# Cross-attention block: seven pieces of score maxima around the score groups, and another order of the dense stage and the first expert groups

### What is the reference?

```python
B, N, M, C, H, d = 32, 56, 1500, 128, 8, 16       # FF = 512; 4 layers of 4 experts, the best 2 are used
# attention block, on layernorm(x)
qh, kh, vh = heads(y @ wq.T + bq), heads(ctx @ wk.T + bk), heads(ctx @ wv.T + bv)
a = softmax(einsum('bhnd,bhmd->bhnm', qh, kh) / sqrt(d))
y = ln(y + merge(einsum('bhnm,bhmd->bhnd', a, vh)) @ wo.T + bo)
y = ln(y + relu(y @ l1.T + b1) @ l2.T + b2)       # the dense stage
x = x + tanh(g_xattn) * y
# expert block, on z = layernorm(x), 4 times
vals, idx = top_k(softmax(z @ router), 2); vals = vals / vals.sum()
z = sum over the two chosen experts of vals * (z + gelu(ln(z) @ w1[e]) @ w2[e])
x = x + tanh(g_ffn) * z
```

### Which lines change?

The six pairs of maxima of 500 columns become seven pairs for each item but the first. The strips 0 and 1 take their 1,500 columns in pieces of 330, 330, 510 and 330, the strips 2 and 3 in three of 500. A piece on strips 0 and 1 stands in front of each score group and a piece on strips 2 and 3 behind it; the piece of 510 stands alone between the weighted sums and the last value tiles. The key groups change banks, and ScalarE copies all keys after the last exponentials. In the dense stage and in the first four expert groups the order of the work changes on all engines; GpSimd splits 2, 2 and 4 weight pieces in the groups 1 to 3 where it split 3, 3 and 2.

```diff
 
             return v[:, b, :] if is_int(b) else v[:, bass.ds(b, 1), :].rearrange("p o w -> p (o w)")
-        K_BANKS, V_BANKS, SHIFT_BANK = (7, 7, 6), (7, 7, 7), 5
-        M_BANKS = (5, 6) * 6
-        MAXES = STRIPS * GROUPS
-        PAIRS = MAXES // 2
+        V_BANKS, SHIFT_BANK, MAX_BANK = (7, 7, 7), 5, 5
+
+        def key_banks(b):
+
+            return (7, 7, 6) if b < 2 else (7, 6, 7)
+
+
+        def max_pieces(b):
+
+            if b == 0:
+                return [(st, r, r * KW, (r + 1) * KW) for r in range(GROUPS) for st in (0, 2)]
+            return [(0, 0, 0, 330), (2, 0, 0, 500), (0, 1, 330, 660), (2, 1, 500, 1000),
+                    (0, 3, 990, 1500), (0, 2, 660, 990), (2, 2, 1000, 1500)]
+
+        def pieces_until(b):
+
+            return 0 if b == 0 else len(max_pieces(0)) + (b - 1) * len(max_pieces(1))
...
             scale(LN_OUTER, 0)
             scale(LN_THREE, 1)
             first_routing(0)
+            scale(LN_THREE, 2)
             scale(LN_OUTER, 1)
-            scale(LN_THREE, 2)
+            scale(LN_THREE, 3)
+            gaps(0)
+            weigh_experts(0, 0)
             first_routing(1)
             scale(LN_OUTER, 2)
-            gaps(0)
-            scale(LN_THREE, 3)
-            weigh_experts(0, 0)
             first_routing(2)
             gaps(1)
             scale(LN_OUTER, 3)
...
                 f, r = follower(l, g), settled(l, g)
                 if l == 0 and g == 0:
                     return
-                if l == 0 and g == 1:
-                    cuts = 0, 1, 3
-                elif l == 0:
-                    cuts = (3, 4, 6) if g == 2 else (6, 7, 8)
+                if l == 0:
+                    cuts = (None, (0, 0, 2), (2, 2, 4), (4, 5, 8))[g]
                 else:
                     cuts = 2 * g, 2 * g + 1, 2 * g + 2
-                first = l == 0 and g == 2
-                if r is not None and not first:
+                if r is not None:
                     gaps(r[0])
                 if f is not None:
                     normalise_e(f[0], f[1], lambda i: y_grp[0:TP, i, :])
                     TS(y_tm[0:TP, chunk(f[2]), :], y_grp[0:TP], ones32[0:TP, 0:1], 1.0, mul, mul).then_inc(y_saved, 1)
-                if first:
-                    gaps(r[0])
...
                 probabilities(b, 0, par)
                 if b:
                     copy_sums(b - 1)
+                if b < B - 1:
+                    value_copy(b + 1, 1 - par, 0, 1)
                 if part == 1:
                     tokens_copy(c, ASK_BANK)
                 if part == 3:
                     second_gained(c, ASK_BANK)
-                if b < B - 1:
-                    value_copy(b + 1, 1 - par, 0, 1)
                 probabilities(b, 1, 1 - par)
                 if b == B - 1:
                     dense_hidden(0, 0)
                     if part == 2:
                         second_norm(c)
                     value_copy(b + 1, 1 - par, 2, 3)
-                if b < B - 2:
-                    key_copy(b + 2, par, 0, 1)
                 probabilities(b, 2, par)
                 if b < B - 2:
-                    key_copy(b + 2, par, 1, GROUPS)
+                    key_copy(b + 2, par)
...
+            step(V.memset(part_max[:], -3.0e38))
...
             def maximum(b, j):
-                dve.wait_ge(max_mm, b * MAXES + (2 * j + 2))
-                r, st = divmod(2 * j, STRIPS)
-                V.tensor_reduce(out=part_max[0:PAIR, st:st + 2, r], in_=psum[0:PAIR, 5:7, 0:KW], axis=AX.X, op=ALU.max).then_inc(max_read, 1)
+                st, slot, k0, k1 = max_pieces(b)[j]
+                dve.wait_ge(max_mm, 2 * (pieces_until(b) + j + 1))
+                V.tensor_reduce(out=part_max[0:PAIR, st:st + 2, slot], in_=psum[0:PAIR, MAX_BANK:MAX_BANK + 2, 0:k1 - k0],
+                                axis=AX.X, op=ALU.max).then_inc(max_read, 1)
...
-            output_bias(0)
-            output_bias(1)
+            for l in range(LAYERS):
+                output_bias(l)
...
-            def maximum(b, par, k):
-
-                r, st = divmod(k, STRIPS)
-                rows = slice(st * SR, (st + 1) * SR)
-                if k == 0:
+            def maxima(b, par, j):
+
+                st, slot, k0, k1 = max_pieces(b)[j]
+                if j:
+                    pe.wait_ge(max_read, pieces_until(b) + j)
+                else:
                     pe.wait_ge(q16_done, b + 1)
-                if st == 0:
-                    pe.wait_ge(k16_done, b * GROUPS + (r + 1))
-                mm(bank[M_BANKS[k]][0:PAIR, 0:KW], q16[par][rows, :], k16[par][rows, r * KW:(r + 1) * KW]).then_inc(max_mm, 1)
+                pe.wait_ge(k16_done, b * GROUPS + (k1 + KW - 1) // KW)
+                for i in range(2):
+                    rows = slice((st + i) * SR, (st + i + 1) * SR)
+                    mm(bank[MAX_BANK + i][0:PAIR, 0:k1 - k0], q16[par][rows, :], k16[par][rows, k0:k1]).then_inc(max_mm, 1)
...
             def sequence(b, par):
                 more, keys = not is_int(b, B - 1), not (is_int(b) and b >= B - 2)
-                def maxima(k):
-
-                    if k == 0:
-                        pe.wait_ge(k_done, b * GROUPS + 2 * GROUPS)
-                    else:
-                        pe.wait_ge(max_read, (b + 1) * PAIRS + k // 2)
-                    maximum(b + 1, 1 - par, k)
-                    maximum(b + 1, 1 - par, k + 1)
-
+                def next_maxima(j):
+
+                    if j == 0:
+                        pe.wait_ge(k_done, (b + 1) * GROUPS + (2 if b else GROUPS))
+                    maxima(b + 1, 1 - par, j)
+
+                c, part = asked(b)
+                if more and b:
+                    pe.wait_ge(shift_ready, b + 1)
+                    next_maxima(0)
                 scores(b, par, 0)
                 if more:
-                    maxima(0)
-                if not is_int(b, 0):
+                    next_maxima(1 if b else 0)
+                if b:
                     weighted(b - 1, 1 - par, 2, 1 - par)
                 if more:
+                    pe.wait_ge(k_done, (b + 2) * GROUPS)
                     value_tiles(b + 1, 1 - par, 0, 0, 2)
-                    maxima(2)
-                    c, part = asked(b)
+                    if not b:
+                        next_maxima(1)
+                    value_tiles(b + 1, 1 - par, 0, 2, 4)
                     if part == 0:
                         pe.wait_ge(o_copied, b)
                         project(c, ASK_BANK)
                     if part == 3:
                         pe.wait_ge(o_copied, b)
                         asked_features(c, ASK_BANK)
-                    value_tiles(b + 1, 1 - par, 0, 2, 4)
+                    next_maxima(2)
                 else:
                     dense_rows(0, 0)
                 scores(b, par, 1)
                 if more:
-                    maxima(4)
+                    next_maxima(3)
                     pe.wait_ge(v_done, b * GROUPS + (GROUPS + 1))
                     value_tiles(b + 1, 1 - par, 1)
-                    c, part = asked(b)
                     if part == 0:
                         pe.wait_ge(ca_added, c + 1)
                     if part == 1:
                         pe.wait_ge(ca_copied, c + 1)
                     if part == 3:
                         pe.wait_ge(x2_tr_evac, c + 1)
-                weighted(b, par, 0, par, 0, 2)
-                if more:
-                    maxima(6)
-                weighted(b, par, 0, par, 2, 4)
+                weighted(b, par, 0, par)
                 if not more:
                     dense_rows(0, 1)
                 if more:
+                    next_maxima(4)
                     pe.wait_ge(v_done, b * GROUPS + (GROUPS + 2))
                     value_tiles(b + 1, 1 - par, 2)
-                    maxima(8)
+                    next_maxima(5)
                 scores(b, par, 2)
+                if more:
+                    next_maxima(6)
                 if keys:
                     pe.wait_ge(v_done, b * GROUPS + 2 * GROUPS)
                     key_rows(b + 2, par, 0)
-                if more:
-                    maxima(10)
                 weighted(b, par, 1, 1 - par)
                 if not more:
                     dense_rows(0, 2)
                 if keys:
-                    pe.wait_ge(k_done, b * GROUPS + (2 * GROUPS + 1))
+                    pe.wait_ge(max_read, pieces_until(b + 2))
                     key_rows(b + 2, par, 1)
                 if more:
                     spread_shift(b + 1)
                 if keys:
+                    pe.wait_ge(k_done, b * GROUPS + (2 * GROUPS + 1))
                     key_rows(b + 2, par, 2)
...
             dense_rows(3, 3)
-            transposes_e(0, 0)
             dense_tokens(2)
             dense_out(3)
+            transposes_e(0, 0)
+            dense_tokens(3)
             logits(0, 0, 0)
-            dense_tokens(3)
...
                 for e in range(EXPERTS):
                     hidden(l, g, e)
```

(103 more changed lines are left out.)

### What did one profiled run look like?

How to read it: one execution, slowest core, us unless ns; L and a number is a source line. 1 busy time by engine, 2 the same in 40 slices (tenths; PEclk the granted TensorE clock), 3 DMA queues, 4 the chain that set the end, 5 groups by cost and what they waited for, 6 DMA issues and landing times.

```text
span 890.9 us, 36778 instructions
## 1 busy us (share of the span) xinstructions
PE 851.5 (96%) x16188; PEld 629.7 (71%) x16188; DVE 642.0 (72%) x1383; ACT 590.3 (66%) x984; POOL 584.1 (66%) x878
## 2 busy tenths in 40 slices
PE   4899999999999999999999789979999999999997
PEld 3566776777777677777676457858787878788876
DVE  6656666666666666666665578878988988898775
ACT  3656666566665676656665568757677767777775
POOL 7656665665756757657577567898887888786100
PEclk9999999999999999999999999989999999999999
DMA  8112112112122121121102000010101010000000
GB/s 302 35 38 72 45 66 72 48 63 71 40 73 72 39 73 40 71 73 38 38 4 97 1 1 2 2 37 19 43 2 49 6 44 3 1 1 1 13 11 22
DMA packets 10359, 38.44 MB, mean 43 GB/s; under 512 B 1112, under 2 KB 4824, under 8 KB 9184
## 3 DMA queue, kind: packets, MB, share of 16 engines
q1 hardware_dynamic: 9776, 35.39, 11.9%
q10 hardware_dynamic: 432, 0.81, 0.3%
HBM read 35.28 MB, written 0.92 MB: 41 GB/s over the span
## 4 chain that ended last, share of the span: by engine, by line
PE 77%; DVE 12%; POOL 6%; ACT 2%; issue 2%; DMA 1%; SPq 0%; POOLq 0%; DVEq 0%; ACTq 0%
PE psum L1291 65%; PE psum L1398 7%; DVE part_max L951 4%; PE psum L1375 3%; DVE q_region L1192 2%; DMA t<-in_ctx_t 1%; POOL z_grp L554 1%; DVE y_tm L1212 1%; DVE neg L958 1%; PE psum L1646 1%; DVE neg_max L956 1%; POOL w_raw L477 1%; ACT z_tm L653 1%; POOL ln_shift L403 1%; POOL e_scale L547 0%
## 5 line engine op out<-in xcount | busy, mean ns | idle before, releaser
L951 DVE TENSOR_REDUCE part_max<-psum 112x2 f32<-112x1000 f32 x192 | 230.4, 1200 | 132.2 <-PE psum L1291 132.2
L854 ACT ACTIVATE q_region<-psum,b_fold 128x448 f32<-128x448 f32 x256 | 157.5, 640 | 70.3 <-PE psum L1291 61.5
L1192 DVE TENSOR_TENSOR q_region<-q_region 128x448 f16<-128x448 f32 x256 | 167.9, 693 | 45.6 <-ACT q_region L849 44.3
L422 POOL TENSOR_TENSOR q_region<-q_region,ones 128x500 f16<-128x500 f32 x96 | 97.9, 1021 | 145.2 <-ACT q_region L666 145.2
L733 ACT ACTIVATE q_region<-psum 125x1792 f32<-125x1792 f32 x96 | 159.7, 1663 | 46.9 <-PE psum L1291 46.9
L1291 PE MATMUL psum<-q_region 128*112 128x128 f16 (+2 forms) x1920 | 168.4, 246 | 0.0
L1291 PEld LDWEIGHTS psum<-q_region 128*112 128x112 f16 (+1 forms) x1920 | 128.3, 124 | 31.4 <-issue 0.8
L849 ACT CAST q_region<-q_region 128x448 f16<-128x448 f32 x256 | 139.3, 575 | 0.0
L1291 PEld LDWEIGHTS psum<-q,q_region 32*125 32x125 f32 x3072 | 105.3, 184 | 0.2
L1291 PE MATMUL psum<-q,q_region 32*125 32x112 f32 x3072 | 104.6, 268 | 0.0
L1398 PE MATMUL psum<-q_region 125*32 125x56 f32 x6144 | 102.4, 215 | 0.0
(11 more groups left out here) (185 smaller groups left out, 1626.5 us busy)
## 6 DMA issues: line engine op xcount, KB each, us to landing
t<-in_ctx_t SPq DMA_DIRECT2D x32, 750.0 KB, 4.3
w_raw<-in_w SPq DMA_DIRECT2D x8, 1024.0 KB, 5.2
x_tm<-in_x SPq DMA_DIRECT2D x4, 224.0 KB, 6.6
out<-x_tm SPq DMA_DIRECT2D x4, 224.0 KB, 2.5
squares_s<-in_squares ACTq DMA_DIRECT2D x1, 576.0 KB, 5.0
dense_s<-in_dense SPq DMA_DIRECT2D x1, 512.0 KB, 10.9
rows_s<-in_rows ACTq DMA_DIRECT2D x1, 201.0 KB, 7.0
b_raw<-in_b SPq DMA_DIRECT2D x8, 2.0 KB
```

Source lines behind the costliest of these rows:

```text
L422: T(k16[par][:, keys], k32[par][:, keys], ones32[:, 0:1].to_broadcast([P, KW]), mul).then_inc(k16_done, 1)
L854: nc.scalar.activation(h32[par][:, q, :], bank[q][:, 0:CW], ACT.Gelu, scale=1.0 / WS, bias=b1_fold[l % 2][:, k:k + 1]).then_inc(gelu_done, 1)
L951: V.tensor_reduce(out=part_max[0:PAIR, st:st + 2, r], in_=psum[0:PAIR, 5:7, 0:KW], axis=AX.X, op=ALU.max).then_inc(max_read, 1)
L1192: V.tensor_tensor(h_lo[par][:, q, :], h32[par][:, q, :], h_hi[par][:, q, :], sub).then_inc(hlo_done, 1)
```

### What were the times without the change?

| | |
|---|---|
| median of 3 runs | 892.69 us (891.02 to 896.7) |
| profiled execution: time, span | 892.69 us, 890.9 us |
| TensorE matmul busy | 851.5 us (96%) |
| VectorE, ScalarE, GpSimd busy | 642.0, 590.3, 584.1 us |
| chain that ended last: TensorE, VectorE, GpSimd | 77%, 12%, 6% |
| VectorE's 192 reads of the maxima (line 951) | 230.4 us, 1,200 ns each |

### What was expected?

The prediction took TensorE to bound the attention. From 892.7 us it subtracted 9 us for the attention and 6 us for the expert groups, giving 878 us; it predicted 877 us, 80% between 863 and 888.

### Faster or slower?

New time over old: 1.0109, so slower.

The changed kernel took 902.37 us (899.46 to 903.41) where the kernel before took 891.86 us in the same comparison: ratio 1.0109, 95% interval 1.0074 to 1.0143, slower by about 10 us. The forecast was 877 us, faster.

What follows compares the result with a forecast made beforehand.

Steps and rivals of the forecast that it cites:

- TensorE's order bounds the attention, so a shorter order shortens it.: Attention: TensorE's instructions follow almost without a gap, so only shortening its own order counts; six pairs cost 1.8 us per item.
- A couple of pieces around a score group costs one price, 0.30 us.: Score groups: front and rear pairs delay different strips, together 0.30 us; all pairs then cost 1.2 us per item, 0.6 less.
- Couples led by 330 columns do not wait.: Score groups: TensorE should not wait for VectorE's read of a 330-column front pair, as that read is a third shorter.
- The lone piece waits about 0.5 us.: Behind the 510-column pair: only 0.86 us of value tiles plus its own 0.3, so TensorE waits some 0.5 us.
- The first piece ahead of the scores waits for the half-precision keys.: Item start: this wait and the lone pair cost 1.2 us per item against 0.7 saved; 902 us, slower chance 0.06.
- Net 0.3 us less per item.: Attention: savings less the lone pair's wait give about 0.3 us per item, 9 us over 31 items.
- 6 us back in the dense stage and the expert groups.: First expert groups: of TensorE's 9.5 us waiting for the router's tokens, 6 us return through GpSimd's lighter load and reordering.

### Why was the prediction wrong?

The main cause of the slowdown is that TensorE waits for VectorE's reads of the maxima. The largest wait stands behind the piece that stands alone. The new maxima put a piece of 510 columns where only about 0.9 us of other matmuls stand behind it, and VectorE's read of it lasts 1.22 us, so TensorE stood still for 0.51 us in nearly every item. With that read cut to 64 of the 510 columns, and TensorE's work unchanged, the kernel took 887.16 us instead of 902.37. The forecast of 877 us had this wait in its sum. What it had at nothing is a second wait for the same engine, at the pieces around the score groups: 0.55 us per item.

- **TensorE's order bounds the attention, so a shorter order shortens it.** Only half right. It bounded the kernel before, whose waits for the maxima were 0.3 us in the attention. The change made its order shorter and its waits longer: TensorE's busy time fell from 851.5 to 844.4 us while the program grew by 10.
- **A couple of pieces around a score group costs one price, 0.30 us.** Right for TensorE's matmuls: with the reads of the front pieces cut to 64 columns, a score group with its couple took 1.43 us, and scores alone take 1.10. The Trainium skill ("TensorE: Matmul & The Clock Gate", section "Part 3: Packing small matmuls — row/col tiling") states that small matmuls placed on different tiles of 32 rows and columns run concurrently in the array. The 0.33 us for two pieces agree with it.
- **Couples led by 330 columns do not wait.** This is the step that failed. The turn from one piece to the next was known for 500 columns: 0.48 us from issue to the start of the read, 1.20 us of read, 0.06 us until the next piece, 1.74 us in all. For 330 columns the prediction only said that the read is a third shorter, and did not set the whole turn against the time of the scores. It is 0.41 + 0.85 + 0.06 = 1.32 us, against 1.13 us that TensorE needs. So every couple was set by VectorE: the rear piece came 0.04 to 0.19 us late, and the work behind it 0.09 to 0.23 us, 0.55 us per item. With the reads of the front pieces cut to 64 columns the kernel took 893.85 us. The read has a fixed part: 0.85 us for 660 elements a row and 1.22 us for 1,020 leave an estimate of 0.17 us at no elements. The Trainium skill ("VectorE: DVE Perf Modes", section "The TRN2 errata — SBUF-src ops pay a fixed extra latency per instruction") gives 120 cycles plus one per element at 0.96 GHz for a source in PSUM, an estimate of 0.81 us for 660 elements; the trace has 0.85.
- **The lone piece waits about 0.5 us.** Right: 0.51 us. It was in the sum, but it was weighed against a gain that the reads did not let through.
- **The first piece ahead of the scores waits for the half-precision keys.** I named this as the way to slower, at 902 us. That the time agrees is luck: with the lone piece this wait was to turn 0.7 us saved into 0.5 lost, and it was small. The piece stood idle for 0.16 us, and it starts 0.25 us after GpSimd's copy of the queries, which comes behind the half-precision keys. When the front reads were shortened the wait grew to 0.39 us.
- **Net 0.3 us less per item.** Its own terms, 0.7 us saved and 0.5 waited, give 0.2; the measured item is 0.41 us longer (13.37 to 13.78). The saving on TensorE was there: with the front reads shortened, the item without its two idle times is 13.45 - 0.51 - 0.39 = 12.55 us, an estimate, 0.8 below the kernel before. The lone piece's 0.51, the couples' 0.55 and the first piece's 0.16 us outweigh it.
- **6 us back in the dense stage and the expert groups.** Right in size. That order alone, with the old maxima, took 886.18 us against 892.72, 6.5 us less, and the waits for the router's tokens fell from 9.5 to 5.1 us. Whether GpSimd's one weight piece less or the rest of the new order did this was not separated.

The two parts thus make the result: 6.5 us gained by the dense order, some 16 us lost by the maxima. With the lone piece between the halves of the weighted sums and nothing left out, the whole change took 893.94 us: about half of the new maxima's loss was the place of that one piece. No run took both waits away at once.

The dense order gave less inside the changed kernel: 408.1 us from the last exponentials to the end, where it took 404.0 us with the old maxima. TensorE's rows behind the attention show where most of this lies, first with the old maxima, then in the changed kernel:

```profile
488.18 0.65 PE L1313 MATMUL psum<-ident,f_t 128*112 128x128 f32 x4 [0.68 <-DVE f_t L1036]
...
489.42 1.67 PE L1291 MATMUL psum<-qo,squares_s 128*128 128x448 f32 x4
```

```profile
503.65 0.65 PE L1326 MATMUL psum<-ident,f_t 128*112 128x128 f32 x4 [2.01 <-DVE f_t L1049]
...
505.01 3.19 PE L1304 MATMUL psum<-qo,squares_s 128*128 128x448 f32 x4
```

TensorE waits 2.01 us instead of 0.68 for `f_t` from VectorE, which comes to it 1.3 us later after the last exponentials, behind its work on the expert biases. After this wait the granted clock of TensorE was 0.58 from 504.14 to 507.90 us, so for most of it at 1.2 and not 2.4 GHz, and the same four matmuls took 3.19 us instead of 1.67. Together this is 2.9 of the 4.1 us; the rest stays open, and no run separated it.

### What carries over to other kernels?

Where one engine writes a buffer and another must empty it before the next write, the distance between two writes has a floor: issue to start of the read, the read, and the signal back. Work that out for every neighbouring pair of the new order and set it against the work that stands between the two, before any gain from overlap is counted. If a freed engine moves forward, look for the next producer it will meet: three shorter reads freed 0.55 us per item and brought 0.33, as the wait for the queries grew by 0.23.

### What did the runs show of the hardware?

Two pieces, each on two of the four strips of 32 rows, one in front of score matmuls on all four strips and one behind them, cost little more than one: 1.43 us with both, when no read held them up, against 1.10 us without, and a piece alone costs 0.30. And an idle entry is not the only sign of a wait: rear pieces that started 0.06 us after a read ended had none, because the score matmuls before them were still recorded as busy. A wait can also cost more than its length: behind the 2.01 us without work the granted clock was 0.58 for 3.76 us.
